# The last experts of a vision tower: 26 slot tiles written out instead of looped

### What does this kernel compute?

```python
def _L1_ffn_ref(x, Wr, br, W1, b1, W2, b2):
    tokens = x.reshape(-1, d)
    logits = tokens @ Wr + br
    probs = jax.nn.softmax(logits, axis=-1)
    expert = jnp.argmax(probs, axis=-1)
    max_prob = jnp.take_along_axis(probs, expert[:, None], axis=-1)
    h = jax.nn.relu(jnp.einsum('td,edh->teh', tokens, W1) + b1[None])
    y = jnp.einsum('teh,ehd->ted', h, W2) + b2[None]
    out = jnp.take_along_axis(y, expert[:, None, None], axis=1)[:, 0, :]
    return (out * max_prob).reshape(x.shape)
...
h = h + _L1_ffn_ref(_layernorm(h, axis=-1), ...)
```

### Which lines change?

All four engines write the 26 tiles out, with constants as tile numbers and counts. TensorE loads the number of the next tile's expert once, after the output product of tile s - 1 and ahead of the turn of tile s's hidden rows, and keeps it for both products. VectorE loads it once a tile instead of twice. The initial increments of nine semaphores are gone. SyncE waits for the late rows at tile 6 instead of tile 4. The two output row buffers move to another place in memory. The diff, cut to its core:

```diff
-            for u in range(-2, 2):
-                load_rows(0, u, first=True)
-            for n in range(NR // 2):
-                sp.wait_ge(rows_out[n], rows_scattered(n, TT))
-            sp.wait_ge(row13_out, 16)
-            with sp.Fori(1, ST // 4) as i:
-                for u in range(-2, 2):
-                    load_rows(i, u)
...
+            for s in range(ST):
+                if s >= RB:
+                    sp.wait_ge(y_ready, s - RB + 1)
+                if s == FIRST_FULL:
+                    for n in range(NR // 2):
+                        sp.wait_ge(rows_out[n], rows_scattered(n, TT))
+                    sp.wait_ge(row13_out, 16)
+                sp.dma_start(slot_row[s % RB], slots[s * P:(s + 1) * P, :]).then_inc(slots_in[s % RB], 16)
...
-            def pe_tile(i, u, last=False):
-                s, j, r = tile(i, u)
-                first = isinstance(i, int) and i == 0 and u == -2
-                alone = first or u == 0
-                e = expert_of(s) if alone else loaded["this"]
-                if not first:
-                    before = expert_of(s - 1) if alone else loaded["before"]
-                hidden(s, j, e)
-                if not last:
-                    turn_x(i, u + 1)
-                if not first:
-                    outputs(s - 1, 1 - j, before)
-                if u not in (-1, 3):
-                    loaded["this"], loaded["before"] = expert_of(s + 1), e
-                if isinstance(i, int) and i == 0 and u == 3:
-                    pe.wait_ge(tiles_ready, 1)
-                turn_hidden(s, j)
...
+            turn_x(0)
+            expert = expert_of(0)
+            for s in range(ST):
+                hidden(s, expert)
+                if s + 1 < ST:
+                    turn_x(s + 1)
+                if s >= 1:
+                    outputs(s - 1, before)
+                if s + 1 < ST:
+                    if s + 1 == FIRST_FULL:
+                        pe.wait_ge(tiles_ready, 2)
+                    before, expert = expert, expert_of(s + 1)
+                turn_hidden(s)
+            outputs(ST - 1, expert)
...
-            with act.Fori(0, ST // 2 - 1) as i:
-                for j in range(2):
-                    s = i * 2 + j
-                    act_x(s + 1, 1 - j)
-                    act_relu(s, j)
-                    act_hidden(s, j)
...
+            for s in range(ST):
+                if s + 1 < ST:
+                    copy_x(s + 1)
+                relu_hidden(s)
+                copy_hidden(s)
...
-            slot_tiles(dve, dve_tile)
-            finish_rows(ST // 4 - 1, 3)
+            for s in range(ST):
+                expert = dve.value_load(expert_i[0:1, s:s + 1], min_val=0, max_val=E8 - 1)
+                bias_hidden(s, expert)
+                if s >= 1:
+                    finish_rows(s - 1, before)
+                before = expert
+            finish_rows(ST - 1, before)
```

More of the change, by code:

```diff
@@ L55 @@
 ST = T // P + E8
-assert ST % 4 == 2 and ST * P >= (T + E8 * (P - 1)) // P * P
+assert ST % 2 == 0 and ST * P >= (T + E8 * (P - 1)) // P * P
 ROW = 2 * D + 2
 NR = 8
+RB = 4
 EARLY = 13
@@ L248, in build @@
         token_row = [area[:, n * ROW:(n + 1) * ROW] for n in range(NR)]
[L249 to L256, removed]
+        slot_row = [gflat[:, n * ROW:(n + 1) * ROW] for n in range(RB)]
+        x_off = RB * ROW
+        slot_xT = [gflat[:, x_off + n * D:x_off + (n + 1) * D].rearrange("p (k n) -> p k n", k=2) for n in range(2)]
+        x_off += 2 * D
+        hid_rT = [gflat[:, x_off + n * HID1:x_off + (n + 1) * HID1].rearrange("p (k n) -> p k n", k=4)
+                  for n in range(2)]
+        assert x_off + 2 * HID1 <= 2 * E8 * CH
+        out_row = [area[:, NR * ROW + n * D:NR * ROW + (n + 1) * D] for n in range(2)]
+        assert NR * ROW + 2 * D <= w_off - 3 * ST * E8 - ST
         a_off[0] = w_off + 2 * 32 * D
@@ L338, in build @@
         chosen, counted, slot_ready = sem("chosen"), sem("counted"), sem("slot_ready")
-        tiles_ready, first_tiles = sem("tiles_ready"), sem("first_tiles")
+        tiles_ready = sem("tiles_ready")
         empty_set, empty_out, bias_in = sem("empty_set"), sem("empty_out"), sem("bias_in")
@@ L344, in build @@
         row13_out = sem("row13_out")
-        slots_in = [sem(f"slots_in{n}") for n in range(4)]
+        slots_in = [sem(f"slots_in{n}") for n in range(RB)]
         x_turned, x_copied = sem("x_turned"), sem("x_copied")
@@ L382, in ahead @@
             return (c, cj, p + d) if p + d < 4 else (c + 1, 1 - cj, p + d - 4)
[L384 to L394, removed]
         def rows_scattered(n, end):
             return 16 * len([t for t in range(end) if t % NR // 2 == n and t != EARLY])
[L400 to L408, removed]
         block = ctx.enter_context(nc.Block())
@@ L993, in _ @@
                 sp.wait_ge(rows_out[n], rows_scattered(n, EARLY))
-            def load_rows(i, u, first=False):
-                s, j, r = tile(i, u)
-                if not first:
-                    sp.wait_ge(y_ready, s + 1)
-                sp.dma_start(slot_row[r], slots[ds(s * P, P), :]).then_inc(slots_in[r], 16)
-            for u in range(-2, 2):
-                load_rows(0, u, first=True)
-            assert 4 < FIRST_FULL == 6
-            for n in range(NR // 2):
-                sp.wait_ge(rows_out[n], rows_scattered(n, TT))
-            sp.wait_ge(row13_out, 16)
-            with sp.Fori(1, ST // 4) as i:
-                for u in range(-2, 2):
-                    load_rows(i, u)
-            for u in range(-2, 0):
-                load_rows(ST // 4, u)
+            for s in range(ST):
[6 more added lines that the diff above has]
+                sp.dma_start(slot_row[s % RB], slots[s * P:(s + 1) * P, :]).then_inc(slots_in[s % RB], 16)
         @block.gpsimd
@@ L1118, in _ @@
                 j = s % 2
-                pool.wait_ge(y_ready, s + 5)
+                pool.wait_ge(y_ready, s + 1)
                 nc.gpsimd.indirect_dma_start(
@@ L1560, in _, with turn_x @@
             attention(pe, pe_first, pe_step, pe_last)
[L1563 to L1566, removed]
+            def turn_x(s):
+                j, r = s % 2, s % RB
+                pe.wait_ge(slots_in[r], 16 * (s // RB + 1))
+                if s >= 2:
+                    pe.wait_ge(x_copied, s - 1)
                 for k in range(2):
@@ L1572, in expert_of, with hidden @@
             def expert_of(s):
[L1573 to L1577, removed]
+                return pe.value_load(expert_i[0:1, s:s + 1], min_val=0, max_val=E8 - 1)
+            def hidden(s, e):
+                j = s % 2
+                pe.wait_ge(x_copied, s + 1)
+                if s >= 2:
+                    pe.wait_ge(hid_biased, s - 1)
                 for k in range(2):
@@ L1581, in hidden, with turn_hidden @@
                 mm.then_inc(hid_ps, 1)
-            def turn_hidden(s, j):
-                pe.wait_ge(hid_relu, s + 3)
-                pe.wait_ge(hid_copied, s + 1)
+            def turn_hidden(s):
+                j = s % 2
+                pe.wait_ge(hid_relu, s + 1)
+                if s >= 2:
+                    pe.wait_ge(hid_copied, s - 1)
                 for k in range(4):
@@ L1589, in turn_hidden, with outputs @@
                 mm.then_inc(hid_turned, 1)
-            def outputs(s, j, e):
-                pe.wait_ge(hid_copied, s + 3)
-                pe.wait_ge(y_biased, s + 1)
+            def outputs(s, e):
+                j = s % 2
+                pe.wait_ge(hid_copied, s + 1)
+                if s >= 2:
+                    pe.wait_ge(y_biased, s - 1)
                 for k in range(4):
@@ L1598, in outputs @@
                 mm.then_inc(y_ps, 1)
-            loaded = {}
-            def pe_tile(i, u, last=False):
-                s, j, r = tile(i, u)
-                first = isinstance(i, int) and i == 0 and u == -2
-                alone = first or u == 0
-                e = expert_of(s) if alone else loaded["this"]
-                if not first:
-                    before = expert_of(s - 1) if alone else loaded["before"]
-                hidden(s, j, e)
-                if not last:
-                    turn_x(i, u + 1)
-                if not first:
-                    outputs(s - 1, 1 - j, before)
-                if u not in (-1, 3):
-                    loaded["this"], loaded["before"] = expert_of(s + 1), e
-                if isinstance(i, int) and i == 0 and u == 3:
-                    pe.wait_ge(tiles_ready, 1)
-                turn_hidden(s, j)
-            pe.sem_inc(hid_ps, 2)
-            pe.sem_inc(hid_turned, 2)
-            pe.sem_inc(y_ps, 2)
             pe.wait_ge(rows_copied, TT)
             pe.wait_ge(slot_ready, 2)
-            pe.wait_ge(first_tiles, 1)
+            pe.wait_ge(tiles_ready, 1)
             pe.wait_ge(ffn1_in, 32)
-            turn_x(0, -2)
-            slot_tiles(pe, pe_tile)
-            outputs(ST - 1, 1, expert_of(ST - 1))
+            turn_x(0)
[12 more added lines that the diff above has]
```

(46 more changed lines are left out.)

### Where does the old version spend its time?

One profiled execution on the slowest core, in us unless ns is written; L12 is line 12 of the kernel. 1 busy time (PEld: TensorE's weight loads), 2 busy tenths in 40 slices (PEclk: granted clock), 3 DMA queues, 4 the chain that ended last, 5 costly groups with the idle time before them and its releaser, 6 DMA issues.

```text
span 1062.2 us, 17626 instructions
## 1 busy us (share of the span) xinstructions
PE 918.6 (86%) x5865; PEld 591.1 (56%) x5866; DVE 667.5 (63%) x1149; ACT 500.8 (47%) x946; POOL 296.5 (28%) x357
## 2 busy tenths in 40 slices
PE   8997587788778886799999999989999998578996
PEld 6773443333334332446677777747666766346664
DVE  1543887889988989664454445447777777623332
ACT  1225677888888885243222222234444443423332
POOL 4932702232343332000000000046444440522122
PEclk9998859888899888899999999969999998789999
DMA  6273578554212213850411111000000001533231
GB/s 245 101 259 124 185 258 251 146 157 106 54 41 53 54 36 104 365 216 4 140 46 46 46 46 46 0 1 2 1 2 0 0 2 80 179 120 94 65 88 30
DMA packets 96401, 100.67 MB, mean 95 GB/s; under 512 B 64334, under 2 KB 81615, under 8 KB 94672
## 3 DMA queue, kind: packets, MB, share of 16 engines
q1 hardware_dynamic: 93600, 92.52, 27.9%
q0 software_dynamic: 2736, 7.30, 1.8%
HBM read 73.12 MB, written 39.18 MB: 106 GB/s over the span
## 4 chain that ended last, share of the span: by engine, by line
PE 63%; DVE 15%; issue 11%; ACT 7%; DMA 2%; SPq 1%; ACTq 0%; POOL 0%; DVEq 0%; POOLq 0%
PE ps L576 9%; PE ps L638 8%; DVE mem L2116 5%; PE ps L1144 5%; PE ps L1579 5%; PE ps L1595 4%; PE ps L1263 3%; PE ps L1474 3%; PE ps L1408 3%; PE ps L1223 2%; PE ps L1274 2%; PE ps L1420 2%; DVE mem L2100 2%; ACT mem L1723 2%; PE ps L1230 2%
## 5 line engine op out<-in xcount | busy, mean ns | idle before, releaser
L1100 POOL TENSOR_TENSOR mem<-mem 128x296 f32<-128x296 f32 x128 | 86.9, 713 | 352.4 <-ACT mem L1818 312.1
L1723 ACT ACTIVATE mem<-ps 128x512 f32<-128x512 f32 x288 | 155.3, 615 | 32.6 <-PE ps L1223 23.4
L1077 POOL TENSOR_SCALAR mem<-mem,sm 128x16 f32<-128x16 f32 x148 | 107.5, 748 | 186.1 <-PE ps L1263 186.1
L1223 PEld LDWEIGHTS ps<-mem 64*128 64x128 bf16 x1140 | 64.9, 101 | 89.3 <-ACT mem L1723 69.5
L576 PE MATMUL ps<-mem 128*128 (+1 forms) x384 | 109.9, 416 | 0.6 <-DVE mem L549 0.6
L1230 PE MATMUL ps<-mem 64*128 64x512 bf16 x296 | 69.3, 420 | 47.1 <-DVE ps L2105 21.0
L638 PE MATMUL ps<-mem 128*128 128x296 f32 x352 | 99.9, 413 | 2.2 <-DVE mem L702 2.2
L1223 PE MATMUL ps<-mem 64*128 64x128 bf16 x1140 | 95.6, 236 | 7.0 <-ACT mem L1723 6.6
L662 ACT ACTIVATE mem<-ps 128x296 f32<-128x296 f32 x88 | 36.8, 418 | 134.8 <-PE ps L576 134.8
L2100 DVE TENSOR_TENSOR mem<-mem 128x1024 f32<-128x1024 f32 x72 | 88.0, 1222 | 15.0 <-ACT mem L1723 15.0
L2105 DVE TENSOR_TENSOR ps<-mem 128x1024 f32<-128x1024 f32 x72 | 88.4, 1228 | 14.0 <-ACT mem L1748 14.0
(11 more groups left out here) (262 smaller groups left out, 1590.2 us busy)
## 6 DMA issues: line engine op xcount, KB each, us to landing
mem<-gates SPq DMA_DIRECT2D x7, 1184.0 KB, 6.1
mem<-in_w SPq DMA_DIRECT2D x2, 4096.0 KB, 16.3
slots<-mem SPq DMA_DIRECT2D x1, 6682.0 KB, 24.1
mem<-slots SPq DMA_DIRECT2D x26, 257.0 KB, 2.7
mem<-in_patches SPq DMA_DIRECT2D x7, 864.0 KB, 4.5
mem<-factor_rows SPq DMA_DIRECT2D x296, 16.0 KB, 1.8
mem<-factor_rows SPq DMA_DIRECT2D x37, 128.0 KB, 2.3
mem<-delta_rows SPq DMA_DIRECT2D x9, 512.0 KB, 4.6
```

The lines of the kernel that those rows point to most:

```text
L1077: nc.gpsimd.tensor_scalar(c_win4[:, t % WINS * 2 + r, :, w0:w0 + 8].rearrange("p j (x i) -> p j x i", i=2)[:, :, :, i], c_all[:, r * 16:r ...
L1223: mm = nc.tensor.matmul(ps[:, ring_bank(at_), e * BT:(e + 1) * BT], a_stat[64 * r:64 * r + 64, g, e, :], delta_in[b % 2][64 * r:64 * r + 6 ...
L1723: nc.scalar.activation(decay_slots[b % 2][:, :, 4 * k:4 * k + 4], ps[:, ring_bank(at_), :].rearrange("p (e t) -> p t e", e=4), ACT.Exp).th ...
```

### What were the times without the change?

| | us |
|---|---|
| median of 3 runs | 1056.97 (1055.96 to 1059.04) |
| the profiled execution | 1064.03 |
| its span in the profile | 1062.2 |
| TensorE matmuls busy | 918.6 (86% of the span) |
| VectorE busy | 667.5 (63%) |
| ScalarE busy | 500.8 (47%) |
| GpSimd busy | 296.5 (28%) |

### What was predicted before the run?

TensorE was taken to set the pace where the change acts. Six pauses, 7.2 us, plus 6 x 0.26 us of slow first groups gave 8.8 us off: 1056.97 - 8.8 = 1048.2 us, range 1046.0 to 1051.5 us.

### What happened to the run time?

The kernel now needs 1.0% less time.

The changed kernel takes 1045.89 us, the median of 4 runs (1041.45 to 1052.49), beside 1058.01 us for the kernel before (4 runs, 1055.96 to 1059.38). The ratio is 0.9896 with a 95% interval of 0.9847 to 0.9945; on 1058.01 us that is 11.0 us saved, with 5.8 to 16.2 us in the interval.

A forecast was written before the change was run, and what follows sets the result against it.

The forecast's parts named there:

- six pauses of 7.2 us: TensorE, where a tile loads its expert numbers afresh, shows only issue time; removing these saves 7.2 us.
- six slow restarts of 0.26 us: After each pause TensorE's first group takes 1.98 instead of 1.72 us; 6 x 0.26 us is saved.
- VectorE's saved load: One number load fewer on VectorE, busy 6.5 us of 18.1 in such a stretch, is worth nothing.
- the earlier loads of tiles 4 and 5: No longer wait for late rows, but still for buffers of tiles 0 and 1; little moves.
- the fresh load of expert numbers: Pauses stand where tiles load numbers afresh, at the heads of the unrolled middle and each trip; 7.2 us in all.
- The way to the other side: Load ahead not hidden: last 20 tiles each pay 0.71 + 0.26 us, 19.4 us, ending near 1067.6; slower by over 0.3%: 0.03.

### Why was the prediction right, and where it was off?

**The saving.** The prediction took 8.8 us off: six pauses of 7.2 us in which TensorE waited for nothing that the profile shows, and six slow restarts of 0.26 us. The stage of the tiles went from 129.6 to 120.7 us, 8.9 us less, and no pause is left. That is the main cause, and it lies in TensorE alone: with only its tiles written out the stage was 120.9 us and the kernel 9.0 us faster than before (ratio 0.9915, 0.9875 to 0.9955); with all other loops written out and TensorE's kept, the six pauses stayed and the time did not move (0.9990, 0.9959 to 1.0021).

**What moves little.** The prediction held VectorE's saved load, the earlier loads of tiles 4 and 5 and the new buffers for nothing. They share 0.2 us of stage with all that is not TensorE's.

**What a pause is.** The prediction called it the fresh load of expert numbers. That is the larger part and not the whole: with both numbers loaded late in straight code, at the same six tiles, two loads each time brought back 4.48 of the 7.2 us. The other 2.7 us need the loop and the loads together: the loop with the loads taken out, and with them the use of the number as an address, had no pause at all. A load takes TensorE's sequencer 0.30 us for the read and 0.17 us for two small operations on it, and a loop's turn about 0.3 us. From the start of this work to the next matmul two loads took 1.6 us in straight code and 2.3 us with the loop's turn ahead of them, while the matmuls still queued lasted 0.8 us; the rest was the pause. The change starts the load where 2.4 us are left to the next work, the output product's 1.73 us among them. Two loads in that place cost nothing, so it is the place that pays. Within a trip the kernel before already loaded early and showed no pause. No run carried an early number across a trip's head, so whether TensorE's tiles had to be written out for the saving stays open.

The Trainium skill says under "Sequencer Loop" of "Perfetto Trace Analysis" that a sequencer pushes an engine's instructions into a queue and starts control instructions itself. The trace agrees, with loads of 0.30 us on TensorE's sequencer while its matmuls run. Under "Control Flow Timing" of "Advanced Engine Details and Errata" the Trainium skill gives about 108 ns for a compare-and-branch. In the loop without loads the three on TensorE that went round again took 207 to 208 ns and the one that left the loop 76 ns, and the measurement decides.

**The way to the other side.** The prediction priced a load that is not hidden at 0.97 us a tile, what the first pause of two loads had cost. With the one load placed late in every tile the price was 0.33 us a tile: the queued matmuls, 0.8 us, cover the greater part of the way from one load's start to the next matmul, 0.9 us, and a second load comes on top uncovered. The rival did not come about, and for the one load a tile of the change its price was almost three times too high.

**The time.** The median, 1045.89 us, is 2.3 us under the 1048.2 us that were predicted and 0.1 us under the lower end of the range. What the sum lacked was no part of the stage but a term for what stands ahead of it: the time up to the first tile ran from 920.96 to 932.62 us in eight profiled executions, with the same code there but for the initial increments, and the predicted time was counted from a median of three runs of before, 1056.97 us, which with a fourth run was 1058.01 and in 18 and 17 later runs 1059.02 and 1057.85. The ratio's interval, 5.8 to 16.2 us, holds the 8.9 us of the stage; so does that of the kernel that loads two numbers early at six tiles, 7.0 to 13.3 us. Whether the change also moves the part ahead of the tiles by a microsecond or two stays open.
